# Expert gates of one half: from a matmul per step to rows read back from device memory

## The edit

The ring `Gs` has four buffers of 512 values on 128 partitions in the memory of the spread matrix. The gates of the second half are copied from PSUM to `gates_rows`, stored as 64 rows of 512 values in device memory, and for every gated step two rows are read back, each repeated over 64 partitions. The multiply takes them from the ring. The first half keeps its matmul. The rest of the diff renames or drops semaphores.

```diff
+        NG = 4
+        Gs, _ = carve(0, NG, 512)
         H1, at = carve(E0 * HID0, 2, 512)
+        gates_rows, _ = carve(at, 512)
+        gates_dram = nc.dram_tensor("gates_dram", (E0, 512), F32).ap()
...
+            sp.wait_ge(sig["gT_set"], 2)
+            sp.dma_start(gates_dram[:], gates_rows[0:E0, :]).then_inc(sig["gates_stored"], 16)
+            sp.wait_ge(sig["gates_stored"], 16)
+            half = STEPS1 - SHARED1
+
+            sp.wait_ge(sig["mG"], half)
+            for n in range(half):
+
+                if n >= NG:
+                    sp.wait_ge(sig["hg"], half + n - NG + 1)
+                for j in range(2):
+                    row = gates_dram[2 * n + j:2 * n + j + 1, :]
+                    sp.dma_start(Gs[j * HID0:(j + 1) * HID0, n % NG, :], row.broadcast_to([HID0, HALF]))\
+                        .then_inc(gates_in[n % NG], 16)
...
-                        if m == SHARED1:
-                            pe.wait_ge(sig["gT_set"], hf + 1)
-                        if not shared1(i):
+                        if i == SHARED1:
+                            pe.wait_ge(sig["gT_set"], 1)
+                        if hf == 0 and not shared1(i):
...
+                if hf:
+                    cp(gates_rows[0:E0, :], PS[0:E0, GT1[hf], :]).then_inc(sig["gT_set"], 1)
+                    return
                 g = gT[:, hf * HALF:(hf + 1) * HALF]
                 link(cp(g, PS[:, GT1[hf], :]))
...
-                        dve.wait_ge(sig["mG"], gated1(i))
-                        tt(Hg[:, i % 2, :], H1[:, i % 2, :], PS[:, 4 + i % 2, :], ALU.mult).then_inc(sig["hg"], 1)
+                        if i < STEPS1:
+                            dve.wait_ge(sig["mG"], gated1(i))
+                            gate = PS[:, 4 + i % 2, :]
+                        else:
+                            n = i - STEPS1 - SHARED1
+                            dve.wait_ge(gates_in[n % NG], 32 * (n // NG + 1))
+                            gate = Gs[:, n % NG, :]
+                        tt(Hg[:, i % 2, :], H1[:, i % 2, :], gate, ALU.mult).then_inc(sig["hg"], 1)
```

More of the change, by code:

```diff
@@ L235, in flamingo_blocks @@
         load_ints = sem("load_ints")
+        gates_in = [sem(f"gates_in{k}") for k in range(NG)]
         stored = sem("stored")
-        names = """un_set unT_mm consts ranks_set r1_one half_set gain_set spread_set rows_set ints_cast dve_step pool_step
-            ln_var ln_rstd ln_h ln_T hT hT_hi hT_lo w_hi w_lo h_hi h_lo out_ready resid
+        names = """un_set unT_mm consts ranks_set r1_one gain_set spread_set gates_stored ints_cast dve_step pool_step
+            ln_var ln_rstd ln_h ln_T hT hT_lo w_hi w_lo h_hi h_lo out_ready resid
             k0_mm k0_sub k0_exp k0_soft kv0_mm kvb_set q0_mm q0_sub q0_exp q0_soft q0T_mm q0T_set kvo_mm
@@ L245, in flamingo_blocks @@
             r5_mm r5_sub r5_exp sel5 pos5 d5_set dw5_set xs_mm xs_set pt5_mm pt5_set h5_mm h5_set h5_used
-            y5_mm yt_set y5T_mm y5_set kT6_mm kT6_set vT6_mm vT6_set A6_mm A6_set vo_mm vo_set
+            yt_set y5T_mm y5_set kT6_mm kT6_set vT6_mm vT6_set A6_mm A6_set vo_mm vo_set
             gu_mm silu7 h7_set""".split()
@@ L447, in _ @@
             tt = nc.gpsimd.tensor_tensor
-            nc.gpsimd.memset(half_neg[:], -0.5).then_inc(sig["half_set"], 1)
-            pool.wait_ge(sig["half_set"], 1)
+            nc.gpsimd.memset(half_neg[:], -0.5).then_inc(sig["pool_step"], 1)
+            pool.wait_ge(sig["pool_step"], 1)
             def rsqrt(s, batches=range(B)):
@@ L495, in cast_ints @@
                 nc.gpsimd.tensor_copy(fpk, ipk[:]).then_inc(sig["pool_step"], 1)
-                pool.wait_ge(sig["pool_step"], 1)
+                pool.wait_ge(sig["pool_step"], 2)
                 a = B * KEYS
@@ L500, in cast_ints @@
                     .then_inc(sig["pool_step"], 1)
-                pool.wait_ge(sig["pool_step"], 2)
+                pool.wait_ge(sig["pool_step"], 3)
                 nc.gpsimd.tensor_scalar(fpk[:, 0:a], fpk[:, 0:a], FMIN, None, ALU.mult).then_inc(sig["ints_cast"], 1)
@@ L1351, in ln_out @@
                 if s == 1:
-                    copy(hThi[:, b * 256:(b + 1) * 256], PS[:, turn_bank(s, b), SIDE]).then_inc(sig["hT_hi"], 1)
+                    copy(hThi[:, b * 256:(b + 1) * 256], PS[:, turn_bank(s, b), SIDE])
                 if s == 3:
```

## What the kernel has to compute

```python
# _L0_ffn_ref: E = 64 experts, K = 6 chosen, H = 128, F = 64, SHARED_F = 256
scores = jax.nn.sigmoid(x @ router_weight.T)
_, top_idx = jax.lax.top_k(scores + expert_bias[None, :], K)
top_scores = jnp.take_along_axis(scores, top_idx, axis=1)
probs = top_scores / (jnp.sum(top_scores, axis=-1, keepdims=True) + 1e-20)
...
hmid = jax.nn.gelu(jnp.einsum('ech,ehf->ecf', xs, w1), approximate=True)
y = jnp.einsum('ecf,efh->ech', hmid, w2).reshape(E * CAP, h)
pair_w = jnp.where(valid, probs.reshape(-1)[order], 0.0)
y_pair = y[jnp.minimum(slot, E * CAP - 1)] * pair_w[:, None]
out = jnp.zeros((t, h), x.dtype).at[token_of].add(y_pair)
shared = jax.nn.gelu(x @ sw1.T, approximate=True) @ sw2.T
return (out + shared).reshape(b, s, h)
```

## Where the time went without the edit

| what | value |
|---|---|
| median of 3 runs | 488.93 us |
| the profiled execution: its time, its span | 489.67 us, 487.9 us |
| busy in the span: PE, DVE, ACT, POOL | 417.5, 318.8, 261.7, 241.2 us |
| busy in 110 to 171 us (61 us): PE, DVE, ACT, POOL | 59.51, 44.56, 40.62, 47.44 us |
| granted clock of PE in 110 to 171 us | 1.00 |
| GB/s moved by DMA in 110 to 171 us | 1 |

### Profiler output for the unedited kernel

How to read it: one execution, slowest core, us unless ns; L and a number is a source line. 1 busy time by engine, 2 the same in 40 slices (tenths; PEclk the granted TensorE clock), 3 DMA queues, 4 the chain that set the end, 5 groups by cost and what they waited for, 6 DMA issues and landing times.

```text
span 487.9 us, 7211 instructions
## 1 busy us (share of the span) xinstructions
PE 417.5 (86%) x2354; PEld 318.3 (65%) x2354; DVE 318.8 (65%) x864; ACT 261.7 (54%) x586; POOL 241.2 (49%) x257
## 2 busy tenths in 40 slices
PE   3786998899999978987779997878878999598797
PEld 2665786578778834556567886544455898366596
DVE  4777646576988457887565675686757202689953
ACT  1566665756676637854565553055513685344451
POOL 1263889887787839933886560154410001144420
PEclk9897999999999998998889999999977999889999
DMA  8600000000000044000000000300400000000001
GB/s 346 282 1 0 1 1 1 1 0 2 0 0 2 0 173 174 1 2 0 0 1 1 1 1 2 119 1 0 146 29 0 0 2 1 0 2 0 1 1 44
DMA packets 2197, 16.37 MB, mean 34 GB/s; under 512 B 368, under 2 KB 1008, under 8 KB 1264
## 3 DMA queue, kind: packets, MB, share of 16 engines
q1 hardware_dynamic: 2160, 15.91, 8.4%
HBM read 15.39 MB, written 0.52 MB: 33 GB/s over the span
## 4 chain that ended last, share of the span: by engine, by line
PE 38%; POOL 26%; DVE 19%; issue 11%; ACT 3%; DMA 1%; POOLq 0%; ACTq 0%; DVEq 0%
POOL rounded_scores L535 9%; PE banks L921 4%; POOL pair L535 4%; POOL rounded_probsT L535 4%; POOL scores L481 4%; PE banks L1088 3%; DVE smax L1997 3%; PE banks L1162 2%; DVE ln_h L1722 2%; PE banks L928 2%; PE banks L1170 2%; DVE ln_stats L1706 2%; PE banks L1245 1%; DVE in_first L1739 1%; PE banks L1003 1%
## 5 line engine op out<-in xcount | busy, mean ns | idle before, releaser
L456 POOL TENSOR_TENSOR ln_rstd<-ln_var_eps,half_neg 128x2 f32<-128x2 f32 x32 | 22.6, 705 | 113.9 <-DVE ln_var_eps L1711 113.6
L1928 DVE TENSOR_TENSOR scores<-region,banks 128x512 f32<-128x512 f32 x64 | 43.7, 685 | 40.7 <-ACT region L1543 18.4
L1458 ACT ACTIVATE scores<-scores 128x512 f32<-128x512 f32 x48 | 30.3, 631 | 57.1 <-DVE scores L1998 32.7
L1543 ACT ACTIVATE region<-banks 128x512 f32<-128x512 f32 x68 | 40.6, 598 | 35.3 <-PE banks L827 32.2
L535 POOL TENSOR_TENSOR rounded_scores<-scores,rounded_probsT 128x512 fp32r<-128x512 f32 x32 | 42.5, 1331 | 9.8 <-ACT rounded_probsT L1550 9.7
L481 POOL TENSOR_TENSOR scores<-scores 128x192 f32<-128x192 f32 x62 | 36.9, 595 | 15.9 <-ACT scores L1599 8.3
L928 PEld LDWEIGHTS banks<-in_first,scores 128*128 128x128 f32 x192 | 23.9, 144 | 31.4 <-issue 14.5
L1599 ACT ACTIVATE scores<-banks,gates_tok 128x192 f32<-128x192 f32 x78 | 29.3, 420 | 26.7 <-PE banks L1005 16.8
L928 PE MATMUL banks<-in_first,scores 128*128 128x128 f32 x192 | 30.0, 280 | 6.9 <-ACT scores L1458 5.1
L1739 DVE SCALAR_TENSOR_TENSOR in_first<-banks,tanh_gain,in_first 128x256 f32<-128x256 f32 x32 | 15.2, 476 | 31.2 <-PE banks L1197 24.3
L577 POOL TENSOR_TENSOR scores<-scores,smax 128x512 f32<-128x512 f32 x16 | 16.7, 1046 | 36.3 <-DVE smax L1995 36.3
(11 more groups left out here) (307 smaller groups left out, 1191.8 us busy)
## 6 DMA issues: line engine op xcount, KB each, us to landing
in_moe0a<-p_moe0a SPq DMA_DIRECT2D x1, 2176.0 KB, 12.0
in_moe0b<-p_moe0b SPq DMA_DIRECT2D x1, 2176.0 KB, 16.8
w_high<-p_mixw SPq DMA_DIRECT2D x1, 2048.0 KB, 7.7
in_moe0b<-p_moe2b SPq DMA_DIRECT2D x1, 2048.0 KB, 8.4
in_moe0a<-p_moe2a SPq DMA_DIRECT2D x1, 2048.0 KB, 7.8
w_high<-p_gqa SPq DMA_DIRECT2D x1, 1408.0 KB, 5.8
in_first<-p_first SPq DMA_DIRECT2D x1, 1228.0 KB, 5.4
in_attn<-p_attn SPq DMA_DIRECT2D x1, 993.0 KB, 7.4
```

Source lines behind the costliest of these rows:

```text
L1458: A(S[:, i % 6, :], S[:, i % 6, :], ACT.Exp, scale=1.0 if s == 4 else SCALE[s])\
L1543: A(H1[:, i % 2, :], PS[:, 6 + i % 2, :], ACT.Gelu_apprx_tanh).then_inc(sig["h1"], 1)
L1928: tt(Hg[:, i % 2, :], H1[:, i % 2, :], PS[:, 4 + i % 2, :], ALU.mult).then_inc(sig["hg"], 1)
```

## Forecast, written ahead of the run

The prediction took TensorE as the bound before (1.62 us a step) and VectorE and GpSimd taking turns after (about 1.9 us). Undisturbed steps 6 us, mixed steps 7 us and first read 1 us gave +14 us: 503 us, range 494 to 516 us.

## Timing with the edit

Run time went up by 2.7%.

The kernel after the change takes 503.35 us (median of 4 runs, 502.02 to 504.34), the kernel before 488.69 us (median of 4). The ratio is 1.0271, 95% interval 1.0233 to 1.031: slower by 14.66 us (the two medians alone give 1.030, inside that interval). The profiled execution took 502.02 us, with a span of 500.2 us against 487.9 us before.

What follows compares the result with a forecast made beforehand.

Steps and rivals of the forecast that it cites:

- the two engines take turns: Second half's gated steps: VectorE's multiply with both inputs in SBUF and GpSimd's subtraction do not overlap; at least about 1.9 us a step.
- the reads hide: Second half's gated steps: 64 added reads of 128 KB, 256 KB a step, should hide behind a ring of four.
- dropping 32 matmuls gives nothing here: Second half's gate matmuls: 0.23 us each on a full TensorE would free 7.4 us; the +14 us sum credits none.
- About 1.9 us for an undisturbed step: Second half: 1.29 + 0.6 us a step, 0.3 above 1.62; 20 undisturbed steps cost 6 us.
- the forecast's way to the other side: Multiply slips in while GpSimd waits for the cast, costs nothing; 7.4 us gained, 481.5 us; faster by over 1%: chance 0.05.
- a further chance upwards: Gated steps: the cast between multiply and subtraction may leave GpSimd idle during VectorE's turn; no size given.
- 7 us where other work is mixed in: 12 steps where VectorE also builds key blocks and normalises: the multiply adds 0.6 us or somewhat more each, 7 us.
- 1 us for the late first read: Start of the second half's gated steps: first read, behind the store and its wait, may come about 1 us late.
- The falling clock: TensorE's granted clock may fall, with gaps of a quarter of each step; a chance upwards without a size.

## Looking back

### Why the prediction was right

The forecast was 503 us; the kernel takes 503.35 us. The main cause, as the runs show: the second half's gate multiply on VectorE now reads both inputs from SBUF, and so it excludes GpSimd's subtraction, which also reads SBUF and runs in every step. The multiply's mean rose from 685 to 1097 ns, and an undisturbed pair of steps from 3.24 to 3.81 us. With the gelu result put into PSUM, and everything else of the change kept, the multiply took 687 ns and the kernel 486.64 us, 16.7 us less.

- **That the two engines take turns: right.** It was read from key blocks of the kernel before, also SBUF by SBUF, which took 0.68 us or, begun just after GpSimd, 1.79 us. GpSimd did not stand idle beside the short one, as the forecast had it: it began 0.21 us later, and its subtraction took 1.61 us instead of 1.29 us, so the waiting goes both ways. The other half of the proof: with GpSimd's subtraction cut to 64 columns (0.32 us) the multiply, unchanged, took 693 ns and the kernel 479.95 us. The Trainium skill's page "SBUF — State Buffer", section "SBUF: two separate sides", states the rule: a VectorE operation with two SBUF inputs and a GpSimd operation that reads SBUF share a port pair, and whichever starts first holds it for its whole length. The trace agrees: the multiply that came 0.13 us after GpSimd had begun let the cast behind it start 0.57 us after GpSimd's end.
- **That the reads hide: right.** With 56 of the 64 reads left out the kernel took 501.96 us and the multiply kept its 1097 ns.
- **That dropping 32 matmuls gives nothing here: right.** With an unread matmul put back into each step the kernel took 502.29 us. TensorE was full before the change (10.00 of 10 us at 160 to 170 us) and busy for 8.46 us of 10 after it.
- **About 1.9 us for an undisturbed step: right in size, by another path, and wrong in count.** It measured 1.90 us against the 1.59 us that the same ten steps took on average before. The forecast added one turn of GpSimd (1.29 us) and one of VectorE (0.6 us) in every step. In the trace only every second multiply waits for GpSimd (1.71 us). The other takes 0.69 us while GpSimd waits for the cast, as the forecast's way to the other side had it. That wait, which the forecast named only as a further chance upwards, is the rest: in two steps GpSimd subtracts for 2.53 us and stands idle for 1.28 us, some 0.57 us of it behind the held multiply and 0.7 us behind the cast. These 3.81 us come out at nearly twice 1.9 us, in part by luck. The forecast took 20 steps as undisturbed, for 6 us. There were ten intervals, and they cost 3.2 us.
- **7 us where other work is mixed in: the sum held, over more steps.** The first 21 intervals cost 7.0 us, 0.33 us each. The forecast put the same 7 us on 12 steps, 0.6 us each. Part of the turn was already being paid there: VectorE's other operations had waited for GpSimd before the change, and now the multiply waits in their place (a key block that took 1.40 us at 154.03 us before takes 0.68 us at 159.20 us after). How the 7.0 us divide between the two, no run shows.
- **1 us for the late first read: not there.** The first multiply of the half waited for ScalarE in both kernels, 4.48 us before and 4.59 us after, and the read landed in that time. With the gelu result in PSUM, with 56 of the 64 reads left out, and with the matmul put back, the read did end the wait, but the multiply began only 0.2, 0.5 and 0.4 us after the gelu had ended.
- **The falling clock, named only as a chance: it came at the end of the profiled execution.** Between the last multiply's start and the next stage's first normalisation the profile after is 2.9 us longer (11.83 against 8.91 us). 0.9 us of it goes with the last multiply's own turn (1.70 against 0.69 us), and 2.0 us with TensorE at a granted clock of 0.50 from 181 to 190 us, which is 1.2 GHz: with most reads left out and with the matmul put back the turn was the same, the clock stayed at 1.00, and the stretch took 9.84 us. Whether it fell in the kernel's other three timed executions is not known; over the whole span their mean granted clock was 0.946 against 0.939, and they took longer still (502.84 to 504.34 us).

So three terms were mis-sized: the undisturbed steps by 2.8 us too much and the first read by about 1 us too much, while the end of the half, with some 2.9 us in the profile, had no term of its own. They nearly cancel there. The two profiled executions differ by 12.3 us and the medians by 14.66 us, so that the forecast lies within 0.4 us of the measured time is luck; that the turns cost more than the dropped matmuls give back is not.

### What to carry to other kernels

Before an operand of a VectorE operation is moved from PSUM to SBUF, look whether the other input is already in SBUF and whether GpSimd works in the same loop: if so, add GpSimd's operation and VectorE's to one another instead of laying them side by side, and follow two steps of the chain through whatever stands between them, here the cast. Here dropping a matmul of 0.23 us a step gained nothing, and the turns cost 0.3 us a step. The cure was as small as the cause: writing the other operand, the gelu result, into the PSUM banks that the dropped matmul left free turned 503.35 us into 486.64 us.

### What the runs showed that was not expected

- The turns lock into a pattern of two steps. GpSimd runs two subtractions back to back, then idles 1.28 us for multiply and cast. The next multiply becomes ready 0.13 us after GpSimd has taken its second turn, so of every two multiplies one waits in full (1.71 us) and one not at all (0.69 us). In the whole half 13 of the 32 multiplies take 1.7 us; the mean of 1097 ns hides both kinds.
- With the turns taken away, 32 matmuls fewer gained 2.9 us (489.55 to 486.64 us) and not the 7.4 us of their own time: 1.84 us in the ten undisturbed intervals, where TensorE had been full, and 1.29 us in the 21 before them. In the kernel with the gelu result in PSUM, VectorE is busy for 9.83 of 10 us from 130 to 140 us and GpSimd for 9.1 to 9.4 of 10 us from 140 to 170 us, which leaves little room.
- TensorE's granted clock at the end of the half differed between kernels of the same pace. In the kernel after it stood at 0.50 from 181 to 190 us; with the matmul put back, and with most reads left out, it stayed at 1.00 there. What TensorE did before it fell in the kernel after: busy for 7.10 of 10 us in 170 to 180 us. The spans of the three are 500.2, 500.7 and 500.7 us, so this fall does not decide the result: it cost 2.0 us here, and this execution had reached its first gated multiply 1.3 to 1.5 us before the other two. Why it came in one and not in the others is open.

The granted clock (the third figure from the end) of the kernel with the matmul put back, from 183 to 186 us:

```profile
183.00:186.00 3.00, 1.43 (x6) 0.74 (x5) 0.26 (x1) 0.62 (x1) 1.26 (x1) 1.00 0.00 0
```

and of the kernel after:

```profile
183.00:186.00 3.00, 1.65 (x3) 0.83 (x3) 0.00 (x0) 0.43 (x1) 0.83 (x1) 0.50 0.00 0
```

GpSimd's last subtraction, ScalarE's copy of the sums and GpSimd's first normalisation, in the kernel after:

```profile
182.57 1.26 POOL L555 TENSOR_TENSOR pair<-scores,pair 128x512 fp32r<-128x512 f32 x1 [1.28 <-ACT pair L1570]
185.57 0.59 ACT L1593 COPY scores<-banks 128x512 f32<-128x512 f32 x1 [3.08 <-PE banks L847]
191.97 0.69 POOL L476 TENSOR_TENSOR ln_rstd<-ln_var_eps,half_neg 128x2 f32<-128x2 f32 x1 [8.13 <-DVE ln_var_eps L1731]
```

and with the matmul put back:

```profile
183.99 1.26 POOL L555 TENSOR_TENSOR pair<-scores,pair 128x512 fp32r<-128x512 f32 x1 [1.28 <-ACT pair L1573]
186.31 0.58 ACT L1596 COPY scores<-banks 128x512 f32<-128x512 f32 x1 [2.40 <-PE banks L847]
191.40 0.70 POOL L476 TENSOR_TENSOR ln_rstd<-ln_var_eps,half_neg 128x2 f32<-128x2 f32 x1 [6.14 <-DVE ln_var_eps L1734]
```

From the subtraction to the normalisation the first takes 9.40 us and the second 7.41 us. The last multiply began 2.43 us before the subtraction in both, at 180.14 and 181.56 us.
